# Renumbering the rows of a stacked attention operand, and reordering one DMA queue, in an attention and expert kernel

## What was changed

`stack_part` writes slot `slot` of a stack no longer to rows 16 * slot to 16 * slot + 15 but to rows slot, slot + 6, slot + 12 and so on up to 90 + slot: sixteen rows that lie six partitions apart. Left and right side are renumbered alike, so that each row of the left side still meets its partner, and the matmuls on lines 502 and 514 contract the same 96 rows.

In SP's queue the load of x and that of the mask line for image s + 4 now stand ahead of the transfers for the stack of image s + 2, and the mask rows of images 0 and 1 stand behind the stack of image 2 in step 0 instead of ahead of the loop.

```diff
-            eng.dma_start(stack[b % NSTACK][slot * DK:(slot + 1) * DK, side, :, :],
+            eng.dma_start(stack[b % NSTACK][slot:ROWS:6, side, :, :],
                           parts[:, b % NPARTS, part, :]).then_inc(stack_in[b % NSTACK], 16)
...
             stack_parts(1)
-            read_mask(0)
-            read_mask(1)
             sp.dma_start(wo_sb[:, :], woT).then_inc(wo_in, 16)
...
             for s in range(STEPS):
-                if there(s + 2):
-                    stack_parts(s + 2)
-                    read_mask(s + 2)
                 if there(s + 4):
                     load_x(sp, s + 4)
                     load_cond(sp, s + 4)
+                if there(s + 2):
+                    stack_parts(s + 2)
+                    if s == 0:
+                        read_mask(0)
+                        read_mask(1)
+                    read_mask(s + 2)
```

## The computation

```python
q = xt @ Wq.T                                   # 8 heads of 16 channels
scores = scale * einsum('bhqd,bhkd->bhqk', qh, qh)
logits = (scores * cmask + (1.0 - cmask) * NEG) * rmask
attn = softmax(logits, axis=-1)
ctx = einsum('bhqk,bhkd->bhqd', attn, qh)       # then Wo
...
expert, weight = top-1 of 8 experts, from a softmax over the top 2
out = sum over experts of one_hot(expert) * weight * down(silu(gate) * up)
return x + out
```

## Baseline

| what | value |
|---|---|
| median of 3 runs | 282.64 us (281.92 to 282.95) |
| the profiled execution's own time | 282.41 us |
| its span in the trace | 280.6 us |
| PE busy | 230.7 us, 82% of the span |
| DVE, ACT, POOL busy | 145.6, 134.0, 116.4 us |
| queue of SP's DMAs | 31408 packets, 20.74 MB |
| queue of ACT's DMAs | 10688 packets, 5.13 MB |

### Its profile

One profiled execution on the slowest core, in us unless ns is written; L12 is line 12 of the kernel. 1 busy time (PEld: TensorE's weight loads), 2 busy tenths in 40 slices (PEclk: granted clock), 3 DMA queues, 4 the chain that ended last, 5 costly groups with the idle time before them and its releaser, 6 DMA issues.

```text
span 280.6 us, 5235 instructions
## 1 busy us (share of the span) xinstructions
PE 230.7 (82%) x1607; PEld 133.5 (48%) x1607; DVE 145.6 (52%) x366; ACT 134.0 (48%) x318; POOL 116.4 (41%) x213
## 2 busy tenths in 40 slices
PE   3173799999999999999999999721798899898980
PEld 1040465565556555664666644310455555465540
DVE  3874456677677767776778752255022222222230
ACT  1010146677767866777677778530232333232310
POOL 4771452554354325432501010025516656656441
PEclk9999999999999999999999999975599999999995
DMA  5999658767787969886864211010705344334210
GB/s 167 140 124 131 143 118 174 187 138 171 172 183 156 210 174 170 174 191 168 158 134 133 68 39 43 19 39 15 206 11 136 106 119 123 121 108 122 86 35 0
DMA packets 45067, 34.45 MB, mean 123 GB/s; under 512 B 5916, under 2 KB 43055, under 8 KB 45040
## 3 DMA queue, kind: packets, MB, share of 16 engines
q1 hardware_dynamic: 31408, 20.74, 34.7%
q10 hardware_dynamic: 10688, 5.13, 10.4%
q0 software_dynamic: 2944, 8.24, 10.1%
HBM read 16.97 MB, written 7.28 MB: 86 GB/s over the span
## 4 chain that ended last, share of the span: by engine, by line
PE 51%; issue 12%; POOL 11%; DVE 9%; DMA 7%; SPq 5%; ACT 2%; ACTq 0%; POOLq 0%; DVEq 0%
PE bank L526 11%; PE bank L502 10%; PE bank L514 8%; POOL out L351 5%; DVE row_max L806 4%; PE bank L548 4%; PE bank L624 4%; PE bank L556 4%; DMA got<-rows_dram,take_i 4%; PE bank L472 4%; SPq L376 3%; POOL got L355 3%; DMA x_sb<-in_x 2%; DVE ctx_sb L822 2%; DMA cond_all<-in_cond 1%
## 5 line engine op out<-in xcount | busy, mean ns | idle before, releaser
L806 DVE TENSOR_REDUCE row_max<-bank 128x2 f32<-128x512 f32 x128 | 87.7, 690 | 44.6 <-PE bank L502 44.3
L685 ACT ACTIVATE probs<-bank 128x512 f32<-128x512 f32 x128 | 76.1, 597 | 36.3 <-PE bank L514 33.9
L502 PE MATMUL bank<-stack 96*128 96x256 bf16 x256 | 53.7, 299 | 7.5 <-DMA stack<-parts 6.1
L514 PE MATMUL bank<-stack 99*128 99x256 bf16 x256 | 50.4, 279 | 0.2
L526 PE MATMUL bank<-probs,v_sb 128*32 128x256 f32 x512 | 40.8, 392 | 0.2 <-ACT probs L685 0.2
L502 PEld LDWEIGHTS bank<-stack 96*128 96x128 bf16 x256 | 22.4, 104 | 35.2 <-issue 17.4
L351 POOL DMA_INDIRECT out<-y_sb,put_i x23 | 23.2, 1007 | 28.5 <-DVE y_sb L952 15.0
L944 DVE SCALAR_TENSOR_TENSOR act_sb<-silu,got,bank 128x176 f32<-128x176 f32 x23 | 9.1, 398 | 47.3 <-ACT silu L766 40.8
L265 POOL TENSOR_TENSOR qm<-q_sb,cond_all 128x256 f32<-128x256 f32 x15 | 10.9, 725 | 54.0 <-ACT q_sb L670 54.0
L624 PE MATMUL bank<-gu_sb,gotT 128*128 x92 | 33.0, 482 | 0.0
L514 PEld LDWEIGHTS bank<-stack 99*128 99x128 bf16 x256 | 24.6, 100 | 7.4 <-issue 2.5
(11 more groups left out here) (111 smaller groups left out, 294.0 us busy)
## 6 DMA issues: line engine op xcount, KB each, us to landing
stack<-parts SPq DMA_DIRECT2D x126, 64.0 KB, 3.7
stack<-parts ACTq DMA_DIRECT2D x66, 64.0 KB, 3.5
gu_sb<-in_guT SPq DMA_DIRECT2D x8, 352.0 KB, 5.4
rows_dram<-h_sb SPq DMA_DIRECT2D x16, 132.5 KB, 2.9
x_sb<-in_x SPq DMA_DIRECT2D x16, 128.0 KB, 3.1
rows_dram<-in_x SPq DMA_DIRECT2D x16, 128.0 KB, 3.3
cond_all<-in_cond SPq DMA_DIRECT2D x12, 128.0 KB, 3.4
dn_sb<-in_dnT SPq DMA_DIRECT2D x4, 256.0 KB, 4.6
```

The lines of the kernel that those rows point to most:

```text
L502: mm = t_.matmul(bank[h % 2][:, q * T:(q + 1) * T], stack[k][0:ROWS, 0, h, q * P:(q + 1) * P], stack[k][0:ROWS, 1, h, :], start=True, stop ...
L514: mm = t_.matmul(bank[2 + h % 2][:, q * T:(q + 1) * T], stack[k][0:ROWS2, 0, h, q * P:(q + 1) * P], stack[k][0:ROWS2, 1, h, :], start=True ...
L685: a.activation(probs[:, h, :, :].rearrange("p k t -> p (k t)"), bank[2 + h % 2][:, 0:NT * T], ACT.Exp, scale=float(DK) ** -0.5).then_inc(e ...
L806: v.tensor_reduce(row_max[:, b % 2, :, h:h + 1], bank[h % 2][:, 0:NT * T].rearrange("p (q k) -> p q k", q=NT), AX.X, ALU.max).then_inc(max ...
```

## Forecast, written ahead of the run

The prediction took PE to bound the steady steps, so only the ramp could give time back: 6.06 + 0.87 = 6.93 us off 282.41 gives 275.48, stated as 275.7 us since the median stands 0.23 higher; range 273.0 to 278.6 us.

## Timing with the edit

The edit saved 2.9% of the run time.

| what | before | changed |
|---|---|---|
| median | 282.28 us (281.21 to 282.95, 4 runs) | 274.19 us (272.56 to 276.2, 4 runs) |
| profiled execution, its span | 282.41, 280.6 us | 276.2, 274.4 us |

The ratio is 0.9713, interval 0.9656 to 0.977. A second set of runs of the same kernel gave 274.14 us (271.83 to 276.0), ratio 0.9678 (0.9566 to 0.9791).

The account below looks back on a forecast made before the run.

Parts of the forecast that it names:

- x moved ahead, 6.06 us: In the ramp, x of image 4 issued at 17.91 instead of 25.14, so PE's whole 6.06 us stall goes.
- The rows, 0.87 us: First stack lands in 2.8 us, so DVE's first reduction starts at 14.50 instead of 15.37: 0.87 us, 0 at the other end.
- q of image 4 and the first masked scores: On PE in the ramp, both come 6.93 us earlier, from 29.55 to 22.62 and from 34.76 to 27.83.
- The mask rows at nothing: Moving the mask rows of images 0 and 1 behind image 2's stack costs nothing, covered by 3.5 us of landing time.
- Later steps at nothing: After the ramp, the rest costs nothing: matmuls, maxima and expert phase the same, a steady step still 9.5 us.
- The slack of the last stack: Image 15's stack lands at 148.4 and PE wants it at 149.58: slack 1.2 us at the worst.
- The pace of PE: PE's pace doubles at about 42.6 before the change; assumed to move with the work.
- early clock: Rival, chance 0.11: PE's pace rises before step 2, extra gain at most 2.6 us, time 273.1 us.
- The rows that don't matter: Rival, chance 0.14: landings stay 5.7 us, PE waits 1.4 us on image 0's mask row, gain 4.7, time 278.0 us.
- The late clock: Rival, chance 0.08: PE's pace still doubles at 42.6, 3.4 us of the gain is lost, time 279.2 us.
- The slower queue: Rival, chance 0.05: rows six apart take SP longer to issue; at 0.2 us more per issue, 292 us.

Follow-up runs that it names:

- the early mask rows: The changed kernel with the mask rows of images 0 and 1 back ahead of the weights; 274.61 us, ratio 0.973.
- The kernel that makes it true: The new order of SP's queue with the old rows, sixteen neighbours, otherwise the changed kernel; 278.56 us, ratio 0.9874.
- the split version: The changed kernel with one of the two mask tile operations (the copy on line 802) moved from DVE to ACT; 274.51 us, ratio 0.9729.
- the one with the weights moved: One mask operation on ACT as well as the three weight loads moved from SP to ACT's step 0, against the changed kernel; 272.69 us, ratio 0.9664.

## Looking back

### Why the prediction was right

*x moved ahead, 6.06 us.* Right. x was issued at 17.58 (17.91 predicted), landed long before PE asked, and PE waits for no x any more. The order alone removes this stall. What the prediction did not see is that the move is needed in later steps too: with x of image 4 or of 4 and 5 alone moved, PE waits 3.7 to 4.0 us for x again. It had put the later moves down as slack only.

*The rows, 0.87 us.* Right in size and cause: 0.83 to 0.86 measured, at the first reduction and at the transposes, and DVE's mask operations are the cover, as the experiments that moved them show. The landing taken, 2.8 us, was too long (2.0 to 2.2); this changed nothing, since the cover hides it. But the rows are worth more than their term: with the old rows the new order loses 2.96 us (180.89 against 177.93), of which 0.87 is that term and 1.71 the wait on the stack of image 2. The prediction had a wait of that kind in its rival, at the mask row, not in its term. By the rival's own landing of 5.7 us stack 2 would have come at 23.7 + 5.7 = 29.4, after the 28.3 (27.4 + 0.87) at which step 2 would begin; it checked stack 2 for the short landing only.

*q of image 4 and the first masked scores.* Predicted 22.62 and 27.83, measured 22.56 and 27.77.

*The mask rows at nothing.* Right: no wait, and their old place gives the same time.

*Later steps at nothing.* Right: the steady step is 9.5 us. The slack of the last stack, 1.2 us at the worst, came out larger: SP's last issue began at 142.2, landed by about 144.4 at the median of 2.2 us, and PE wanted it at 156.51 - 7.64 = 148.87.

*The pace of PE.* The step that was off. I assumed that the doubling moves with the work, from 42.6 to 35.7. It came at about 33.9, 1.7 us earlier, and in other profiles with the same ramp between 33.3 and about 35.4 (the latest with the early mask rows), so part of this is chance. From the first masked scores to the first turning of a context PE took 15.57 us instead of 16.12: 0.55 us more gain, which carries the difference of 7.64 from 6.93 all but for 0.16. That is the prediction's early clock in a small form. Of the 1.51 us between forecast and median this is 0.71. Another 0.36 is the median of before, 282.28 in the runs beside the changed kernel where the forecast went by 282.64. The last 0.44 lie behind the ranking matmul, inside the spread of the expert phase; no run here ties them to the change. The four executions of the changed kernel alone lie 3.6 us apart, so it is the timelines, not the 1.5 us, that say whether the mechanism was right.

*The rivals.* The rows that don't matter: excluded by the landings. The kernel that makes it true met its number, partly by luck as said above, with the wait in another place. The late clock: excluded, pairs of 0.38 us from 34.20. The slower queue: excluded, an issue takes 599 ns at the median against 600.

### What to carry to other kernels

Where an issuing engine's queue is as full as its consumer, ask of every step, not of the first alone, what is wanted first, and put that first; moving one item cures one step. Spread the partitions that a small transfer writes, where the order of rows is free (16 rows two apart did as well as six apart). When a stall goes, look for the next wait a step further on and for the engine that hid it: here it was DVE's mask, and behind that, in the split version, the issue time of SP.

### What the runs showed that I had not expected

The granted clock row does not show the half pace everywhere. In the changed kernel both stretches, 24.00 to 33.90 and 33.90 to 42.00, read 1.00, but a pair of the same matmuls takes 0.63 us in one and 0.38 in the other. In profiles in which PE's pace rose early and fell back, the row does show it. Busy time by stretch (columns of the earlier trace rows, the granted clock third from the end) of the changed kernel once more, then of the split version:

```profile
24.00:32.00 8.00, 7.56 (x33) 4.36 (x32) 5.81 (x10) 2.70 (x6) 4.42 (x12) 0.50 0.57 129
```

```profile
36.00:41.00 5.00, 5.00 (x30) 1.69 (x29) 2.27 (x4) 2.29 (x4) 0.00 (x0) 0.50 0.51 143
```

The pairs in these two stretches take 0.61 to 0.64 us, and the row reads the lower of the two levels, 1.2 GHz. I take the pairs of 0.63 us at 1.00 for the same level: in these profiles a 1.00 ahead of the row's first fall does not show that the clock is up.

The moment of the doubling is not fixed by the program: two profiles of the changed kernel have pairs of 0.63 and of 0.39 us at the same place around 20 us. PE was at half pace behind the wait of 1.96 us at 35.46 in the split version, but not behind 1.13 us at 33.92 in the one with the weights moved, nor behind 2.44 us with x of images 4 and 5 alone moved, where the scores behind that wait read

```profile
43.08 0.38 PE L507 MATMUL bank<-stack 96*128 96x256 bf16 x2
```

So the length of the wait alone does not decide it; what does stays open.

Less work on the path can be worth nothing: in its one profile the split version reached the masked scores 1.13 us earlier and ranked 1.4 us later, and its median of 274.51 us lies within the noise of the change's 274.19.
